# Moving the next batch's preparation to other units, another memory and other engines in an expert stage

## The edit

- The one table becomes four, one per engine, and each piece has its own unit on each engine. The shared expert's second product and the output product (`shared`, `output`) are in these tables too.
- The next rows are worked on in `xw`, which lies in the memory of `x2T_lo` (the low halves of the transposed rows, idle from unit 2 until the next transposes), and are loaded at expert 2. The result of norm 2 is written to `X`. The `gate` buffer goes: tanh is written to the bank `psM`; logits and routing weights lie in the memory of `xl`, so the copy to `xl` also waits for the store of the weights.
- Norm 2 of batches 1 to 3 runs on ScalarE (scale and bias), norm 3 of batches 0 to 2 on GpSimd, at units 19, 21, 23, 25 and with buffers for statistics of its own. One more small operation makes the bias.
- The scan's output y is loaded after the weights' staging (batch 0) or after the turn (the others), the results are stored from expert 12 on.

```diff
-PREPARE = {
-    13: (("x0", 0, 0), ("x0", 0, 1)),
-    14: (("x0", 0, 2), ("stats", 1, 0)),
...
-    33: (("gate", 0, 0),),
-}
+PE_AT = {
+    3: (("shared", 0), ("shared", 1), ("output", 0),),
+    4: (("shared", 2), ("shared", 3),),
+    6: (("output", 1), ("output", 2),),
+    13: (("output", 3),),
+    18: (("turn", 0),),
+    19: (("turn", 1),),
+    21: (("turn", 2),),
+    24: (("turn", 3),),
+    29: (("x2T", 0), ("x2T", 1), ("x2T", 2),),
+    31: (("x2T", 3),),
+    33: (("gate0", 0),),
+}
+ACT_AT = {
+    9: (("guess1", 0),),
+    11: (("tanh", 0),),
+    13: (("tanh", 1),),
+    14: (("tanh", 2),),
+    15: (("tanh", 3),),
+    17: (("guess3", 0),),
+    26: (("guess2", 0),),
+    27: (("norm2", 0), ("norm2", 1), ("norm2", 2), ("norm2", 3), ("x2T", 0), ("x2T", 1),),
+    28: (("x2T", 2),),
+    30: (("x2T", 3),),
+    33: (("gate0", 0),),
+}
+POOL_AT = {
+    2: (("x0", 0),),
+    3: (("x0", 1),),
+    4: (("x0", 2),),
+    6: (("x0", 3),),
+    10: (("yx", 0),),
+    11: (("yx", 1),),
+    13: (("yx", 2),),
+    14: (("yx", 3),),
+    19: (("norm3", 0),),
+    21: (("norm3", 1),),
+    23: (("norm3", 2),),
+    25: (("norm3", 3),),
+}
+DVE_AT = {
+    2: (("shared", 0), ("shared", 1), ("x3", 0), ("stats1", 0),),
+    3: (("shared", 2), ("shared", 3),),
+    4: (("stats1", 1),),
+    5: (("x3", 1),),
+    6: (("x3", 2), ("stats1", 2),),
+    7: (("stats1", 3),),
+    8: (("stats3", 0), ("var1", 0),),
+    9: (("newton1", 0), ("norm1", 0),),
+    10: (("stats3", 1), ("norm1", 1), ("norm1", 2),),
+    11: (("gmul", 0),),
+    12: (("x3", 3), ("norm1", 3),),
+    13: (("gmul", 1),),
+    14: (("stats3", 2), ("gmul", 2),),
+    15: (("stats3", 3), ("gmul", 3),),
+    16: (("var3", 0), ("turn", 0),),
+    17: (("newton3", 0),),
+    18: (("turn", 1),),
+    19: (("stats2", 0),),
+    20: (("turn", 2),),
+    21: (("stats2", 1),),
+    22: (("stats2", 2),),
+    23: (("turn", 3),),
+    24: (("stats2", 3),),
+    25: (("var2", 0),),
+    26: (("newton2", 0),),
+    27: (("x2T", 0), ("x2T", 1),),
+    28: (("x2T", 2),),
+    29: (("x2T", 3),),
+}
...
+        xw = nc.alloc_sbuf_tensor_at("x_work", [P, TT, HID], F32, offset=x2T_at + KT * T * 4)
+        rows = nc.alloc_sbuf_tensor_at("route_rows", [NE, 2, T], F32, offset=xl_at)
...
-                nc.scalar.activation(gate[:, n % 2, :], X[b % 2][:, n, :], ACT.Tanh, scale=0.5) \
-                    .then_inc(S["tanh_done"], 1)
+                if n >= 1:
+                    act.wait_ge(S["yg_done"], CT * b + n)
+                nc.scalar.activation(psM[:, :], xw[:, n, :], ACT.Tanh, scale=0.5).then_inc(S["tanh_done"], 1)
...
+            elif kind == "norm2":
+                act.wait_ge(S["refined"], 2 * (b + 1))
+                if n == 0:
+                    free_x(act, b)
+                nc.scalar.activation(X[b % 2][:, n, :], xw[:, n, :], ACT.Identity, bias=bias[:, n:n + 1],
+                                     scale=rstd[:, n:n + 1]).then_inc(S["x2_done"], 1)
...
+        def free_x(eng, b):
+            if b == 1:
+                eng.wait_ge(S["cw_lo"], NCH)
+            elif b > 1:
+                eng.wait_ge(S["stored"], 16 * TT * (b - 1))
+
+        def refine(dve, step, b, i):
+            dve.wait_ge(S["guess_done"], 2 * b + i)
+            rsqrt_newton(nc.vector, step, rstd[:, :], var[:, :], tmp[:, :])
+            nc.vector.scalar_tensor_tensor(bias[:, :], mv[:, :, 0], -1.0, rstd[:, :], ALU.mult, ALU.mult) \
+                .then_inc(S["refined"], 1)
...
+        def last_norm(eng, engine, b, t):
+            eng.wait_ge(S["last_refined"], b + 1)
+            x = X[b % 2]
+            engine.tensor_scalar(x[:, t, :], x[:, t, :], last_mv[:, t, 0:1], last_rstd[:, t:t + 1],
+                                 ALU.subtract, ALU.mult).then_inc(S["out_done"], 1)
...
-                        if e == 6:
...
+                        if e == 2 and b + 1 < B:
+                            sp.wait_ge(S["up_done"], NU * b + 2)
+                            for h in range(2):
+                                load_x(sp, b + 1, h)
+                            if b == 0:
+                                for n in range(EARLY + 1, NCH):
+                                    load_chunk(sp, n)
+                            else:
                                 sp.wait_ge(S["ygT_done"], TT * (b + 1))
                                 load_y(sp, b + 1)
+                        if e == 5 and b == 0:
+                            sp.wait_ge(S["cw_lo"], NCH)
+                            load_y(sp, 1)
+                        if e == STORE_AT and b > 0:
+                            store_out(sp, b - 1)
...
                             act.wait_ge(S["xl_done"], b + 1)
+                            act.wait_ge(S["wT_stored"], 16 * (b + 1))
                             nc.scalar.copy(xl[0][:, :], gbank("xl", b, 0)).then_inc(S["xl_hi"], 1)
```

More of the change, by code:

```diff
@@ L1224 @@
-PSUM_KINDS = ("turn", "x2T", "gate")
+PE_AT = {
[10 more added lines that the diff above has]
+    33: (("gate0", 0),),
+}
+ACT_AT = {
[11 more added lines that the diff above has]
+}
@@ L1226 @@
+LAST_KINDS = ("x3", "stats3", "var3", "newton3", "norm3")
+STORE_AT = 12
 UNITS = [("s", 0, t) for t in range(2)] + [("e", e, t) for e in range(NE) for t in range(2)]
@@ L1234 @@
 SLOT = [n % 3 for n in range(8)] + [(3, 4, 0, 1)[n % 4] for n in range(NCH - 8)]
-FEED = {2: tuple(range(11, NCH))}
 USES = [SLOT[:n].count(SLOT[n]) for n in range(NCH)]
@@ L1261, in expert_phase @@
         yg = sb("yg", [P, CT, T])
-        gate = sb("gate", [P, 2, HID])
         outb = sb("outb", [P, HID])
         rbias = sb("rbias", [P, NE])
+        x2T_at = nc.sbuf_base
         x2T = pair("x2T", [P, KT, T])
+        xl_at = nc.sbuf_base
         xl = pair("xl", [P, T])
+        xw = nc.alloc_sbuf_tensor_at("x_work", [P, TT, HID], F32, offset=x2T_at + KT * T * 4)
+        rows = nc.alloc_sbuf_tensor_at("route_rows", [NE, 2, T], F32, offset=xl_at)
         wb = sb("wb", [P, 3, T])
@@ L1273, in expert_phase @@
         rstd = sb("rstd", [P, TT])
+        bias = sb("mean_rstd", [P, TT])
+        last_stats = sb("last_stats", [P, TT, 6])
+        last_mv = sb("last_mv", [P, TT, 2])
+        last_var = sb("last_var", [P, TT])
+        last_rstd = sb("last_rstd", [P, TT])
+        last_tmp = sb("last_tmp", [P, TT])
         tmp = sb("mtmp", [P, TT])
@@ L1279, in expert_phase @@
         wsum = sb("wsum", [P, TT])
-        logits = gate[0:NE, 1, :]
-        wT = gate[0:NE, 0, :]
-        lat = [m[:, 0, :] for m in x2T]
+        wT, logits = rows[:, 0, :], rows[:, 1, :]
+        lat = [x2T[0][:, n, :] for n in range(2)]
         psG = ps("psG", [P, 2, T])
@@ L1324, in load_x @@
         def load_x(sp, b, h):
-            sp.dma_start(X[b % 2][:, 2 * h:2 * h + 2, :],
+            sp.dma_start(xw[:, 2 * h:2 * h + 2, :],
                          d["acc"].rearrange("(b t p) n -> b p t n", b=B, p=P)[b, :, 2 * h:2 * h + 2, :]) \
@@ L1343, in x2T_bank, with prepare_pe @@
             return psU[:, n, :] if b == 0 else psM[:, :]
-        def prepare_pe(pe, b, kind, i, n):
+        def prepare_pe(pe, b, kind, n):
             if kind == "turn":
@@ L1367, in prepare_pe @@
                 mm.then_inc(S["x2T_done"], 1)
-            elif kind == "gate" and n == 0:
+            elif kind == "gate0":
                 pe.wait_ge(S["x2T_lo"], KT * (b + 1))
@@ L1373, in prepare_pe @@
                 mm.then_inc(S["logits_ps"], 1)
-            elif kind == "gate":
+            elif kind == "gate1":
                 pe.wait_ge(S["logits_sb"], b + 1)
@@ L1387, in guess, with prepare_act @@
             nc.scalar.activation(rstd[:, :], rstd[:, :], ACT.Exp, scale=-0.5).then_inc(S["guess_done"], 1)
-        def prepare_act(act, b, kind, i, n):
-            if kind == "guess":
-                guess(act, b, i)
+        def prepare_act(act, b, kind, n):
+            if kind == "guess1":
+                guess(act, b, 1)
+            elif kind == "guess2":
+                guess(act, b, 2)
             elif kind == "tanh":
                 act.wait_ge(S["norm_done"], TT * b + n + 1)
[L1396 to L1399, removed]
-                nc.scalar.activation(gate[:, n % 2, :], X[b % 2][:, n, :], ACT.Tanh, scale=0.5) \
-                    .then_inc(S["tanh_done"], 1)
+                if n >= 1:
+                    act.wait_ge(S["yg_done"], CT * b + n)
+                nc.scalar.activation(psM[:, :], xw[:, n, :], ACT.Tanh, scale=0.5).then_inc(S["tanh_done"], 1)
                 if n == CT - 1:
                     nc.scalar.preload_act_table_set("natural_log_exp_and_others")
+            elif kind == "norm2":
[4 more added lines that the diff above has]
+                                     scale=rstd[:, n:n + 1]).then_inc(S["x2_done"], 1)
             elif kind == "x2T":
@@ new lines, in refine, with prepare_dve @@
+        def refine(dve, step, b, i):
[3 more added lines that the diff above has]
+                .then_inc(S["refined"], 1)
+        def prepare_dve(dve, step, b, kind, n):
```

(162 more changed lines are left out.)

22 lines of the change are left out of this document (3 added, 19 removed).

## What the kernel has to compute

```python
x = _layernorm(x + attn(x))                       # norm 1
x = _layernorm(x + y_scan * silu(x))              # gate (tanh form), norm 2
xl     = x @ Wdown.T                              # 128 latent columns
probas = sigmoid(x @ Wg.T); top 8 of probas + biases -> w_dense
shared = x @ sw1.T * sqrelu(x @ swg.T) @ sw2.T
for e in range(16):
    acc += w_dense[:, e] * (xl @ rw1[e].T * sqrelu(xl @ rwg[e].T) @ rw2[e].T)
x = _layernorm(x + shared + acc @ Wup.T)          # norm 3
```

## The kernel as it stood

| | us |
|---|---|
| median of 3 runs | 1786.36 |
| lowest, highest | 1784.48, 1789.6 |
| the profiled execution's own time | 1787.66 |
| its span in the trace | 1785.9 |
| TensorE busy | 1454.9 (81%) |
| VectorE busy | 1333.0 (75%) |
| GpSimd busy | 1225.3 (69%) |
| ScalarE busy | 1035.3 (58%) |

### One profiled run, no edit

How to read it: one execution, slowest core, us unless ns; L and a number is a source line. 1 busy time by engine, 2 the same in 40 slices (tenths; PEclk the granted TensorE clock), 3 DMA queues, 4 the chain that set the end, 5 groups by cost and what they waited for, 6 DMA issues and landing times. The chain is left out here.

```text
span 1785.9 us, 23300 instructions
## 1 busy us (share of the span) xinstructions
PE 1454.9 (81%) x7632; PEld 1157.0 (65%) x7632; DVE 1333.0 (75%) x2391; ACT 1035.3 (58%) x2397; POOL 1225.3 (69%) x601
## 2 busy tenths in 40 slices
PE   4551589999979999899999799971686986986997
PEld 1110478878868878788878688851465665665675
DVE  3995278899788899788998788883457477477476
ACT  3884256666656666566666566662366456456465
POOL 1342169999799999799997899994485155145143
PEclk9775789999989999899999899995798998998998
DMA  4446423434624344443345333223341031031021
GB/s 152 155 169 222 153 83 119 136 89 142 206 75 132 120 151 140 155 121 115 101 147 178 101 119 119 71 72 127 122 136 36 19 112 36 19 112 36 19 77 48
DMA packets 122817, 198.24 MB, mean 111 GB/s; under 512 B 10868, under 2 KB 60536, under 8 KB 121160
## 3 DMA queue, kind: packets, MB, share of 16 engines
q1 hardware_dynamic: 122696, 196.75, 34.6%
HBM read 150.18 MB, written 46.53 MB: 110 GB/s over the span
## 5 line engine op out<-in xcount | busy, mean ns | idle before, releaser
L1188 POOL TENSOR_TENSOR state<-state,Cn 128x1024 f32<-128x1024 f32 x128 | 310.6, 2426 | 52.5 <-DVE state L1104 52.5
L1754 POOL TENSOR_TENSOR act_buf<-act_buf,wb 128x512 f32<-128x512 f32 x128 | 167.3, 1307 | 250.8 <-ACT act_buf L1655 250.8
L1194 POOL TENSOR_TENSOR y_sb<-y_sb,state 128x1024 f32<-128x1024 f32 x128 | 307.9, 2406 | 45.0 <-DMA y_sb<-scratch_y 34.8
L1177 POOL TENSOR_TENSOR state<-dtu_sb,Bn 128x1024 f32<-128x1024 f32 x128 | 314.0, 2453 | 29.6 <-DMA Bn<-scratch_bc 16.4
L1104 DVE TENSOR_TENSOR_SCAN state<-dA,state 128x512 f32<-128x512 f32 x256 | 310.6, 1213 | 18.1 <-POOL state L1177 15.3
L944 ACT ACTIVATE dA<-dt_sb,negA 128x512 f32<-128x512 f32 x256 | 177.4, 693 | 127.3 <-DVE state L1104 126.2
L573 PE MATMUL psP<-x_hi,w_hi 128*128 128x512 f32 (+1 forms) x512 | 187.9, 367 | 64.0 <-DVE w_lo L1008 43.7
L1790 DVE TENSOR_TENSOR hid_lo<-psU,hid_hi 128x512 fp32r<-128x512 f32 x136 | 93.8, 690 | 115.9 <-ACT hid_hi L1667 115.1
L575 PE MATMUL psP<-x_hi,w_lo 128*128 128x512 f32 (+1 forms) x512 | 178.5, 349 | 0.0
L574 PE MATMUL psP<-x_lo,w_hi 128*128 128x512 f32 (+1 forms) x512 | 178.4, 349 | 0.0
L573 PEld LDWEIGHTS psP<-x_hi,w_hi 128*128 128x128 f32 x512 | 101.0, 197 | 84.7 <-issue 45.3
(11 more groups left out here) (235 smaller groups left out, 4466.5 us busy)
## 6 DMA issues: line engine op xcount, KB each, us to landing
Bn<-scratch_bc SPq DMA_DIRECT2D x64, 256.0 KB, 4.0
x_hi<-scratch_xs SPq DMA_DIRECT2D x32, 512.0 KB, 4.9
x_lo<-scratch_xs SPq DMA_DIRECT2D x32, 512.0 KB, 6.0
Cn<-scratch_bc SPq DMA_DIRECT2D x64, 256.0 KB, 3.4
scratch_acc<-acc_sb SPq DMA_DIRECT2D x64, 256.0 KB, 2.1
wb<-scratch_wT SPq DMA_DIRECT2D x64, 256.0 KB, 3.2
acc_sb<-scratch_acc SPq DMA_DIRECT2D x48, 256.0 KB, 3.1
w_stage<-in_w SPq DMA_DIRECT2D x32, 256.0 KB, 3.2
```

The source lines that it names most:

```text
L1177: nc.gpsimd.tensor_tensor(st[:, k % 4], dtu[:, 2 * h:2 * h + 2, :], Bn[:, state % NB, :].unsqueeze(1).broadcast_to([P, 2, T]), ALU.mult).t ...
L1188: nc.gpsimd.tensor_tensor(st[:, k % 4], st[:, k % 4], Cn[:, state % NB, :].unsqueeze(1).broadcast_to([P, 2, T]), ALU.mult).then_inc(S["gat ...
L1194: nc.gpsimd.tensor_tensor(y[:, 2 * h:2 * h + 2, :], y[:, 2 * h:2 * h + 2, :], st[:, k % 4], ALU.add).then_inc(S["piece_done"], 1)
L1754: nc.gpsimd.tensor_tensor(act_[:, N % 3, :], act_[:, N % 3, :], wb[:, E % 3, :], ALU.mult) \
```

## Measured

Faster: a run takes 3.3% less time than it did.

The changed kernel takes 1729.15 us (median; 1722.61 to 1732.97) against 1787.66 us before, a ratio of 0.9673, 95% interval 0.9651 to 0.9695: 58.5 us or 3.3% faster. The forecast was 1738 us with a range of 1716 to 1766 us.

A forecast was written before the change was run, and what follows sets the result against it. It took waits in order, with no engine full, to bound the preparing batches. Savings of 14.5 + 4 - 2.4 = 16 us a batch, 48 us in three, took 1786.4 to 1738 us, range 1716 to 1766.

The forecast's parts named there:

- The forecast's own measure: Units 13 to 33: 74.5 us with preparation, 39.8 us in the last batch, so preparing costs 34.7 us a batch.
- the sum: Per preparing batch: 14.5 us of waits gone, plus 4, less 2.4, net 16 us; 48 us in three batches.
- TensorE's wait for the gated rows ahead of the turn: TensorE's transposes of the gated rows: a wait of 5.0 us a batch, nearly all to go.
- ScalarE's wait for the variance ahead of its rsqrt guess: ScalarE's rsqrt guesses: 6.2 us a batch, nearly all to go with each guess a unit after its variance.
- The wait for the rows from memory: GpSimd: 3.3 us a batch, counted in three batches, nearly all to go by loading the rows at unit 2.
- 7.1 us wait for norm 2 ahead of the transposes: TensorE's transposes wait 7.1 us a batch for the second norm; 4 us saved, norms staying in one burst on ScalarE.
- units 2 to 15 become denser: Four row additions of 1.27 us on GpSimd, against slack near 0.7 us a unit, cost 2.4 us a batch.
- The strongest way to slower: GpSimd's norm at 6 us delays twelve products by about 4.7 us each, 56 us, ending near 1794 us; slower overall 0.06.

## Review

### Why the prediction held

**The main cause.** The time fell by 58.5 us (1787.7 to 1729.2) because the preparation's pieces were put where their producers are already done, so that TensorE and ScalarE, which take their instructions in order, no longer stand still in the middle of the experts. With every piece put back at its old unit, but the new memory, the early load and the norms on ScalarE and GpSimd kept, the kernel took 1801.6 us against 1787.0 us for the kernel before, measured beside it. With the norms alone put back on VectorE it took 1729.5 us, the same as the changed kernel. So the places make the gain; the engines of the norms make none, though the change's title names them.

**The forecast's own measure.** It took preparing to cost 34.7 us a batch, the difference of a batch that prepares and the last batch, which prepares nothing, and expected 16 us of it to go. In the changed kernel's third batch the same difference is 13.4 us in units 13 to 33 (57.9 less 44.6) and 3.1 us in units 2 to 13, where it was 0: preparing costs 16.5 us, 18.2 less. The whole batch became 22.9 us shorter, because two things came on top that the sum held at nothing: 2.7 us that the last batch gained too, and 1.9 us between unit 33 and the next unit 2.

**The sum, term by term**, for one preparing batch; the three preparing batches became 15.4, 21.6 and 22.9 us shorter.

- TensorE's wait for the gated rows ahead of the turn, 5.0 us a batch, was forecast to go, since gating now ends three units before the turn. It went; no such wait is left in any of the three. With the first turn alone moved next to the last gate product again, 4.6 us of wait a batch came back and the kernel took 1740.5 us, 11.3 us more. But units 13 to 18, where the wait stands, grew by only 1.8 to 2.2 us a batch: the length of a wait is not yet its price, and the sum took it as such.
- ScalarE's wait for the variance ahead of its rsqrt guess, 6.2 us a batch, was forecast to go. It fell to 0.7 us. With the guesses alone put back one unit, 3.5 us of wait and 3.4 us of time a batch came back (1739.4 us).
- The wait for the rows from memory, 3.3 us, went too, but the sum counted it in three batches. It stood in two: 6.7 us in all, not 10. Units 13 to 18, where it stood, took 19.1 and 19.0 us in the second and third batch before, but 15.8 in the first.
- Of the 7.1 us wait for norm 2 ahead of the transposes, the prediction kept 4 us, since the four norms stay in one burst. That wait fell to 3.7 us, but units 27 to 33 became only 4.1, 0.6 and 1.8 us shorter in the three batches (24.3 to 22.5 in the third), although one of the two guesses' waits had stood there too. Three transposes now follow each other on one bank, and each waits for ScalarE's and VectorE's copies of the one before (7.0 us in two batches, 3.4 before). Mis-sized.
- The step that was incomplete: "units 2 to 15 become denser", at a cost of 2.4 us. The cost itself came out near, 3.1 us (31.0 us in units 2 to 13 of the third batch, 27.9 in those of the last), but not where it was put: units 2 to 8, which hold the four row additions, take 17.6 us in both batches, and all 3.1 us stand in units 8 to 13. What was put at nothing is what the change takes out of these units in every batch: in the last one they fell from 35.4 to 27.9 us, so that in the third batch they became 4.4 us shorter with more work in them. The shared expert's second product had stood right behind its units, where TensorE's weight loads waited 2.1 us a batch for VectorE to take the results out of the banks; one unit later is worth 2.3 us (put back alone: units 2 to 8 took 19.9 us against 17.6). And norm 3 has left units 8 to 11 (units 8 to 13 of the last batch: 12.3 to 10.3 us). This is not all gain: norm 3 now stands in units 13 to 33, which take 44.6 us in the last batch against 39.8 before. In the first batch units 2 to 13 grew from 34.4 to 39.8 us, with the additions beside the weights' splitting on GpSimd. A wait of 3.8 us for y stands there as well, but with the norms back on VectorE it was gone and the stretch took 39.8 us all the same.
- Not in the sum: the first unit 2 came 4.6 us later, since the weights' chunks are now issued behind the next rows, which wait for unit 1's product; ScalarE's wait for that chunk grew from 2.8 to 7.5 us.

So the mechanism is the one that was forecast, but that 48 us came as near to the measured 58.5 is in part luck: the load was counted once too often and units 27 to 33 gave less than expected, while terms that the sum did not hold gave more.

**What the sum left out in units 13 to 27.** In the third batch they became 14.7 us shorter, where the three waits in them (3.3 + 3.1 + 5.0 us) would give 11.4. Two candidates show in the rows.

The first is TensorE's clock. In the kernel before, its matmuls in units 13 to 16 of the second batch (start us, duration, idle before):

```profile
1464.43 0.39 PE L1336 MATMUL psU<-xl_lo,cw_hi 128*128 128x512 f32 x1
1464.66 0.40 PE L1337 MATMUL psU<-xl_hi,cw_lo 128*128 128x512 f32 x1
1469.71 0.80 PE L1335 MATMUL psA<-hid_hi,cw_hi 128*128 128x512 f32 x1 [4.65 <-DVE hid_lo L1790]
1470.30 0.63 PE L1336 MATMUL psA<-hid_lo,cw_hi 128*128 128x512 f32 x1
1470.73 0.63 PE L1337 MATMUL psA<-hid_hi,cw_lo 128*128 128x512 f32 x1
```

Before the idle 4.65 us they start 0.23 us apart, after it 0.43 us, the lower of the two clock levels (1.2 instead of 2.4 GHz). The Trainium skill (TensorE: Matmul & The Clock Gate, What's actually happening) says that the throttled state is the default and that activity releases the throttle; the trace agrees, 0.43 against 0.23 us. In units 13 to 27 the granted clock was 0.83 before, 1.00 after and 0.89 with the old places put back. But the time does not follow it. In units 13 to 18 the kernel before took 19.03 us at 0.82 in the third batch, with the wait for the rows, and 15.78 us at 0.94 in the first, without it; the kernel with the old places and the early load took 15.74 us at 1.00. The difference is the 3.3 us of the wait, with nothing for the twelve slow matmuls behind it. Units 18 to 27 of the three preparing batches before took 31.2, 31.1 and 31.1 us at 0.81, 0.89 and 0.84:

```profile
1344.53:1375.72 31.19, 23.92 (x93) 18.64 (x92) 24.28 (x39) 20.41 (x34) 17.38 (x14) 0.81 0.13 43
1478.01:1509.08 31.07, 22.59 (x92) 17.45 (x91) 23.94 (x39) 20.41 (x34) 17.40 (x13) 0.89 0.14 42
1611.26:1642.37 31.11, 24.11 (x92) 18.54 (x91) 24.31 (x39) 20.42 (x34) 17.40 (x14) 0.84 0.16 43
```

So no row shows that the lower clock cost time in these units: their time does not follow it.

The second is a wait of TensorE that is none of the three. In the third batch before, VectorE ran the four norm 1 in one burst ahead of a product's low part, and TensorE stood still for 3.38 us until that came:

```profile
1613.01 2.86 DVE L1428 TENSOR_SCALAR x<-x,mv,rstd 128x512 f32<-128x512 f32 x4
1615.79 0.68 DVE L1790 TENSOR_TENSOR hid_lo<-psU,hid_hi 128x512 fp32r<-128x512 f32 x1
1616.52 0.80 PE L1335 MATMUL psA<-hid_hi,cw_hi 128*128 128x512 f32 x1 [3.38 <-DVE hid_lo L1790]
```

In the changed kernel the four stand in units 9, 10 and 12, and no idle time of TensorE in units 13 to 27 of the third batch is longer than 1.04 us. This fits the missing 3.3 us in size, but no run moved norm 1 alone, so it is not shown.

**The strongest way to slower** was GpSimd's norm, an operation without a row, at 6 us. It takes 2.08 us, more than the 1.27 us of an addition, and is spread over every second unit, where GpSimd has about 0.7 us a unit to spare. In four successive units it cost 4.0 us a batch, as the kernel with the old places shows (units 8 to 13: 16.35 us against 12.33).

**What is left**: units 27 to 33 of the third batch still take 22.5 us, against 12.8 us in the last batch, at a granted clock of 0.85. The chain of the changed kernel there, second batch (start us, us, what):

```profile
1481.12 2.93 ACT x L1462 x4
1484.10 1.13 PE psM L1420 x4
1485.25 0.59 ACT x2T_hi L1466
1485.87 0.70 DVE x2T_lo L1519
1486.62 1.13 PE psM L1420 x4
```

Norms, transposes and copies follow each other with no unit's work between them.

### What to carry to other kernels

When several in-order engines share a pipeline, place a side task per engine: the engines lag behind each other, so a consumer in its producer's own unit waits for that lag. How many units it has to stand behind depends on the two engines: here one unit more took the guess's wait from 4.2 us a batch to 0.7, while TensorE's turn still waited 4.6 us one unit behind the gate product and waited for nothing three units behind it. Add up the waits that end last in the stage and count in how many of the stages each really stands. Then hold each wait, and a low clock too, against the distance of the units' starts with and without it, since an engine that is not the one waited for can stand still or run slowly at no cost. Look also at what a change takes out of a stretch before calling it denser.

### What was not expected of the hardware

GpSimd's norm (subtract and multiply by two per-row columns, 128x512 float32) took 2.08 us, longer than its product of two full tensors, 1.30 us, though it reads one tensor less. With the norms put back on VectorE the same norm took 0.54 to 0.64 us on average there (1400 to 1620 us), but 1.58 to 1.59 us in the four that started together with one of GpSimd's products of 1.30 us (1678 to 1694 us). ScalarE's four norms in a row took 2.93 us.
